# Experts of a mixture routed, scattered and run in two groups of 1,024 tokens, in one program part with the mixer behind them

## What was changed

Tokens are routed in two groups of 1,024, each with its own expert tiles (at most 2 x 1024 / 128 + 7 = 23, together 46). Group 0 is picked, ranked and scattered (16 indirect DMAs) ahead of group 1; 4 scatters of group 1 are issued ahead of the first tile and 12 between the stores of the first 18 tiles. The loads back are 3, 8, 12, 11 and 12 tiles. The router's and the shared expert's instructions are put in another order, and so are `root`, `mask` and the layer norms in front. The second bias is no longer a matmul: `b2_wide`, each expert's bias with the shared one's added, on all partitions, is added to the tile. The token's weights are applied when results are added to `X`, chunk by chunk, inside the retention stage. The next part is no part of its own: semaphores are cleared during tile 5, and `reused` holds the engines until then. The stacks `q_st` and `k_st` get their constant rows by 16 DMAs instead of GpSimd's memsets.

```diff
-        TOK = (6, 5)
+        TOK, NUM = (0, 1), (6, 5)
+        LOGIT, DOWN = (6, 5), (4, 6)
         V_STEP = 13
         SBANK = (2, 3, 4, 7)
...
+        NR_G = 2
+        NN = NT // NR_G
+        GTI = 2 * NTOK // NR_G // P + E - 1
+        NTI = NR_G * GTI
+        NSLOT = -(-NTI // TPC) * TPC
+        HOT_STEP, POS_STEP, TILE_STEP = 18, (30, 33), 37
+        LOADS = ((0, 3), (3, 11), (11, 23), (23, 34), (34, 46))
...
+        CLEAR_TILE = 5
+        xs_dram = nc.dram_tensor("xs_dram", [NSLOT * P, XW], F32).ap()
         y_dram = nc.dram_tensor("y_dram", [2 * NTOK + TPC * P, D], F32).ap()
 
...
-                sp.wait_ge(s3["sent0"], 16 * NT)
-                sp.wait_ge(s3["sent1"], 16 * NT)
-                for i in range(0, NTI + 1, TLOAD):
-                    sp.dma_start(xs[:, i:i + TLOAD], xs_dram[i * P:(i + TLOAD) * P].rearrange("(n p) d -> p n d", p=P)).then_inc(s3[f"xs_in{i // TLOAD}"], 16)
-                for i in range(NY):
-                    sp.wait_ge(s3[f"y_out{i}"], 16 * ((NTI - 1 - i) // NY + 1))
-                for c in range(NCH):
-                    sp.dma_start(y_tok[:, ts(c, TPC)], y_dram[2 * CH * c:2 * CH * (c + 1)].rearrange("(n p k) d -> p n (k d)", p=P, k=2)).then_inc(s3[f"y_in{c // 2}"], 16)
+                for i, (lo, hi) in enumerate(LOADS):
+                    if lo % GTI == 0:
+                        for j, rows in enumerate((NN // 2, NN // 2, NN)):
+                            sp.wait_ge(s3[f"sent{lo // GTI}_{j}"], 16 * rows)
+                    sp.dma_start(xs[:, lo:hi], xs_dram[lo * P:hi * P].rearrange("(n p) d -> p n d", p=P)).then_inc(s3[f"xs_in{i}"], 16)
...
+                def send(g, k, n):
+                    j = 2 if k else int(n >= NN * g + NN // 2)
+                    pool.indirect_dma_start(xs_dram[:, :], bass.IndirectOffsetOnAxis(pos_u[:, k, n:n + 1], 0), xr[:, n, :], None).then_inc(s3[f"sent{g}_{j}"], 16)
+
+                def scatter(g, m):
+
+                    k, n = m // NN, NN * g + m % NN
+                    if m == 0:
+                        pool.wait_ge(s3["xn_ready"], NN * (g + 1))
+                        pool.wait_ge(s3["route"], TILE_STEP * g + POS_STEP[0])
+                    if k and m % (NN // 2) == 0:
+                        pool.wait_ge(s3[f"sent{g}_{m // (NN // 2) - 2}"], 16 * NN // 2)
+                        row_ids(1, n, n + NN // 2)
+                        pool.wait_ge(s3["route"], TILE_STEP * g + POS_STEP[1])
+                    send(g, k, n)
+
+                row_ids(0, 0, NT)
...
+                for m in range(2 * NN):
+                    scatter(0, m)
+                for m in range(4):
...
-                    ids = xs[:].bitcast(U32)[:, i, D:D + 1]
-                    pool.indirect_dma_start(y_dram[:, :], bass.IndirectOffsetOnAxis(ids, 0), y_buf[i % NY][:], None).then_inc(s3[f"y_out{i % NY}"], 16)
+                    if i == CLEAR_TILE:
+                        pool.wait_ge(s2["v_ready"], NCH)
+                        clear(pool, used)
+                        pool.sem_inc(reused, 1)
+                    rows = xs[:].bitcast(U32)[:, i, D:D + 1]
+                    pool.indirect_dma_start(y_dram[:, :], bass.IndirectOffsetOnAxis(rows, 0), y_buf[i % NY][:], None).then_inc(s3[f"y_out{i % NY}"], 16)
+                    if i % 3 and i < 18:
+                        scatter(1, 4 + 2 * (i // 3) + i % 3 - 1)
...
+                def ranks(g):
+                    if g:
+                        pe.wait_ge(s3["route"], TILE_STEP * (g - 1) + 27)
+                    else:
+                        pe.wait_ge(s3["consts"], 3)
+                        pe.wait_ge(s3["xnT_ready"], NCH)
+                    pe.wait_ge(s3["route"], TILE_STEP * g + HOT_STEP)
+                    flat = hot[:].rearrange("p n e -> p (n e)")
+                    pe.matmul(PS[:, 7, 0:NN * E], tri[:], flat, start=True, stop=True)
+                    pe.matmul(PS[:, 7, NN * E:2 * NN * E], ones_sq[:], flat, start=True, stop=True).then_inc(s3["rank_ps"], 1)
+
+                turn_num(B - 2)
                 turn_x(0)
-                turn_num(B - 1)
-                turn_x(1)
+                values(B - 1)
                 pe.wait_ge(s3["ones_ready"], 2)
                 route_in(0)
+                turn_x(1)
+                turn_num(B - 1)
+                route_out(0)
+                route_in(1)
+                route_out(1)
                 pe.wait_ge(shared_in, 32)
                 up(0)
                 turn_x(2)
-                pe.wait_ge(s2["h_ready"], B - 1)
-                route_out(0)
-                route_in(1)
-                up(1)
-                route_out(1)
                 route_in(2)
                 turn_x(3)
                 route_out(2)
                 route_in(3)
+                up(1)
                 route_out(3)
                 down(0)
+                ranks(0)
                 up(2)
-                pe.wait_ge(s2["h_ready"], B)
                 down(1)
-                pe.wait_ge(s3["consts"], 3)
-                pe.wait_ge(s3["xnT_ready"], NCH)
-                pe.wait_ge(s3["route"], HOT_STEP)
-                flat = hot[:].rearrange("p n e -> p (n e)")
-                pe.matmul(PS[:, 7, 0:NT * E], tri[:], flat, start=True, stop=True)
-                pe.matmul(PS[:, 7, NT * E:2 * NT * E], ones_sq[:], flat, start=True, stop=True).then_inc(s3["rank_ps"], 1)
                 up(3)
+                ranks(1)
                 down(2)
                 down(3)
-                pe.wait_ge(s3["wgt_ready"], 1)
-                for c in range(NCH):
-                    if c:
-                        pe.wait_ge(s3["wgtT_ready"], c)
-                    for j in range(TPC):
...
+                def gate_exp(g):
+                    act.wait_ge(s3["route"], TILE_STEP * g + 2)
+                    act.activation(lg[:], lg[:], ACT.Exp).then_inc(s3["exp_ready"], 1)
+
...
+                def logits_top(g):
+
+                    dve.wait_ge(s3["lg_ps"], NCH // NR_G * (g + 1))
+                    lgp = PS[:, LOGIT[g], ts(g, NN * E)].rearrange("p (n e) -> p n e", e=E)
+                    step(dve.tensor_reduce(top[:], lgp, axis=AXX, op=ALU.max))
+                    step(dve.tensor_tensor(lg[:], lgp, bc(top), ALU.subtract))
+
+                def choose(g):
...
+                    step(dve.tensor_tensor(gap, top2[:], top[:], ALU.subtract))
...
+                    step(dve.tensor_tensor(hot[:], pick1[:], pick2[:], ALU.add))
+                    assert steps[0] == TILE_STEP * g + HOT_STEP
...
+                def positions(g):
+
+                    dve.wait_ge(s3["consts"], 4)
+                    dve.wait_ge(s3["rank_ps"], g + 1)
+                    got = PS[:, 7, 0:NN * E].rearrange("p (n e) -> p n e", e=E)
+                    row = lambda t: t[:].rearrange("p e n -> p (e n)")
...
+                    step(dve.scalar_tensor_tensor(beg_t[:], end_t[:], float(GTI * g), pad_t[:], ALU.add, ALU.subtract))
...
+                    for k, pick in enumerate((pick1, pick2)):
+                        step(dve.tensor_tensor(hit[:], hot[:], pick[:], ALU.mult))
+                        step(dve.tensor_reduce(pos_f[:], hit[:], axis=AXX, op=ALU.add))
+                        step(dve.tensor_copy(pos_u[:, k, ts(g, NN)], pos_f[:]))
+                        assert steps[0] == TILE_STEP * g + POS_STEP[k]
+                    step(dve.tensor_tensor(tile_cmp[:], tile_no[:].unsqueeze(2).broadcast_to([1, GTI, E]),
...
+                    assert steps[0] == TILE_STEP * (g + 1)
...
+                ln_rows(dve, s3, 1, xr)
+                square_sum(B - 2)
+                scale_add(B - 3)
+                square_sum(B - 1)
+                scale_add(B - 2)
+                stats3(2)
+                scale_add(B - 1)
+                logits_top(0)
+                stats3(3)
+                ln_rows(dve, s3, 2, xr)
+                ln_rows(dve, s3, 3, xr)
+                choose(0)
+                add_shared(0)
+                positions(0)
+                logits_top(1)
+                add_shared(1)
+                choose(1)
+                positions(1)
                 add_shared(2)
                 add_shared(3)
-                dve.wait_ge(s3["x_added"], NCH)
...
+                b2f = b2_wide[:].rearrange("p e (k d) -> p (e k) d", k=IC)
+
+                def tile_out(i, block):
                     dve.wait_ge(s3["t_down_ps"], i + 1)
                     if i >= NY:
                         dve.wait_ge(s3[f"y_out{i % NY}"], 16 * (i // NY))
-                    dve.tensor_scalar(y_buf[i % NY][:], PS[:, 4 + i % 2, 0:D], xs[:, i, D + 1:D + 2], None, ALU.mult).then_inc(s3["y_ready"], 1)
-
+                    dve.tensor_tensor(y_buf[i % NY].rearrange("p (k d) -> p k d", k=IC), PS[:, 4 + i % 2, 0:D].rearrange("p (k d) -> p k d", k=IC),
+                                      b2f[:, ds(block, IC), :], ALU.add).then_inc(s3["y_ready"], 1)
+
...
+            stage.close()
+
+            sems.close()
...
+            y_tok = loc("y_tok", [P, NT, 2 * D])
...
 
```

(175 more changed lines are left out.)

333 lines of the change are left out of this document (131 added, 202 removed).

## The computation

```python
def _L0_ffn_ref(x, Wr1, br1, Wr2, br2, Ws1, bs1, Ws2, bs2, We1, be1, We2, be2):
    I = 512; E = 8; K = 2
    xf = x.reshape(-1, Cc)
    logits = jax.nn.relu(xf @ Wr1 + br1) @ Wr2 + br2
    gates = jax.nn.softmax(logits, axis=-1)
    tg, ti = jax.lax.top_k(gates, K)
    tg = jax.nn.softmax(tg / K, axis=-1)
    out = jax.nn.silu(xf @ Ws1 + bs1) @ Ws2 + bs2          # shared expert
    for e in range(E):
        h = jax.nn.silu(xf @ We1[e] + be1[e]) @ We2[e] + be2[e]
        w = jnp.sum(tg * (ti == e), axis=-1)
        out = out + w[:, None] * h
...
x = x + _L0_ffn_ref(_layernorm(x, axis=-1), ...)
x = x + _L1_attn_ref(_layernorm(x, axis=-1), ...)           # retention over each sequence
```

## The kernel as it stood

| quantity | value |
|---|---|
| median of 3 runs | 795.54 us (791.65 to 798.24) |
| profiled execution, own time | 794.71 us |
| profiled execution, span | 792.5 us |
| TensorE matmul busy | 495.7 us (63%) |
| VectorE busy | 473.5 us (60%) |
| ScalarE busy | 285.8 us (36%) |
| GpSimd busy | 268.0 us (34%) |
| mean granted TensorE clock | 0.799 of full speed |

### Its profile

One profiled execution on the slowest core, in us unless ns is written; L12 is line 12 of the kernel. 1 busy time (PEld: TensorE's weight loads), 2 busy tenths in 40 slices (PEclk: granted clock), 3 DMA queues, 4 the chain that ended last, 5 costly groups with the idle time before them and its releaser, 6 DMA issues. The chain is left out here.

```text
span 792.5 us, 10794 instructions
## 1 busy us (share of the span) xinstructions
PE 495.7 (63%) x3522; PEld 344.6 (43%) x3522; DVE 473.5 (60%) x1058; ACT 285.8 (36%) x549; POOL 268.0 (34%) x318
## 2 busy tenths in 40 slices
PE   2389678782656898249995165444878777591007
PEld 2265577651434477239995023311334333240006
DVE  1766998942446453215552587567668783376984
ACT  1234000004544561015563110113556567267544
POOL 1600443451244307724553342452223211006700
PEclk9968998996675897659998587556889999796557
DMA  5650000002250201151113100122222200000001
GB/s 153 125 74 0 1 0 0 0 2 81 89 150 2 106 1 45 47 152 38 36 35 92 41 1 0 31 74 73 71 79 66 76 23 3 0 1 0 0 0 53
DMA packets 42510, 36.14 MB, mean 46 GB/s; under 512 B 5487, under 2 KB 37564, under 8 KB 42460
## 3 DMA queue, kind: packets, MB, share of 16 engines
q1 hardware_dynamic: 39676, 30.62, 14.2%
q0 software_dynamic: 2784, 4.89, 2.0%
HBM read 23.72 MB, written 11.58 MB: 45 GB/s over the span
## 5 line engine op out<-in xcount | busy, mean ns | idle before, releaser
L1888 DVE TENSOR_REDUCE neg_max<-PS 128x4 f32<-128x1024 f32 x64 | 76.5, 1222 | 28.9 <-PE PS L1565 28.2
L1753 ACT ACTIVATE pt<-PS 128x1024 f32<-128x1024 f32 x64 | 65.6, 1025 | 49.6 <-PE PS L1590 49.5
L1000 ACT ACTIVATE hid<-PS,b1T 128x128 f32<-128x128 f32 x156 | 44.7, 368 | 67.3 <-PE PS L841 67.3
L472 POOL TENSOR_TENSOR qs<-state,qT 128x1024 f32<-128x1024 f32 x16 | 38.0, 2387 | 83.8 <-DVE state L1082 67.1
L1082 DVE TENSOR_TENSOR_SCAN state<-rhoT,upd 128x256 f32<-128x256 f32 x64 | 54.8, 916 | 1.2
L561 POOL DMA_INDIRECT y_dram<-hid,xs x39 | 37.6, 965 | 49.9 <-DVE hid L1276 49.9
L638 PE MATMUL PS<-wo_rep,qs 128*128 128x128 f32 x256 | 38.0, 319 | 19.2 <-POOL qs L472 19.2
L305 DVE TENSOR_SCALAR xnw<-X,mv,rstd 128x128 f32<-128x128 f32 x80 | 31.4, 520 | 27.6 <-POOL rstd L337 21.3
L638 PEld LDWEIGHTS PS<-wo_rep,qs 128*128 128x128 f32 x256 | 36.7, 232 | 22.3 <-issue 22.3
L1601 PE MATMUL PS<-pt,v 128*32 128x256 f32 x512 | 43.1, 411 | 1.1 <-ACT avT L1759 0.6
L841 PE MATMUL PS<-hid 128*128 128x128 f32 x312 | 43.6, 285 | 0.0
(11 more groups left out here) (355 smaller groups left out, 1202.0 us busy)
## 6 DMA issues: line engine op xcount, KB each, us to landing
max_bc<-max_dram SPq DMA_DIRECT2D x8, 512.0 KB, 4.0
parts_dram<-qk_parts SPq DMA_DIRECT2D x8, 384.0 KB, 2.8
xs_dram<-pad_rows SPq DMA_DIRECT2D x4, 650.0 KB, 12.4
xs<-xs_dram SPq DMA_DIRECT2D x4, 650.0 KB, 7.3
w2a<-in_L_ffn_We SPq DMA_DIRECT2D x8, 256.0 KB, 5.4
w1a<-in_L_ffn_We SPq DMA_DIRECT2D x1, 2048.0 KB, 9.0
xs<-y_dram SPq DMA_DIRECT2D x4, 512.0 KB, 5.6
q_st<-parts_dram SPq DMA_DIRECT2D x16, 96.0 KB
```

What stands on the lines that cost most here:

```text
L472: pool.tensor_tensor(qs[g][:], state[g][:], qT[:, ds(b * T, T)].unsqueeze(1).broadcast_to([P, HALF, T]), ALU.mult).then_inc(s1[f"qs{g}"], 1)
L1000: act.activation(hid2[i % 2][:, k, :], PS[:, i % 2, ts(k, P)], ACT.Silu, bias=b1T[:, ds(now + k, 1)]).then_inc(s3["t_hid"], 1)
L1753: act.activation(pt[n % NPB][:], PS[:, 4:6, :].rearrange("p h (n t) -> p h n t", t=T), ACT.Exp).then_inc(s5["exp_ready"], 1)
L1888: dve.tensor_reduce(neg_max[:, :, :, g].rearrange("p n h -> p h n"), PS[:, ts(f % 2, HG), :].rearrange("p h (n t) -> p h n t", t=T), axis= ...
```

## Forecast, written ahead of the run

The prediction took a chain, not a compute engine, as the limit: experts wait until every token is scattered. It summed 33.5 - 13.3 - 4 + 8.5 - 4 - 2 = 18.7 us, so 795.5 becomes 777 us, 80% range 765 to 788.

## Measured

Change in run time: -3.9%.

| | median us | runs |
|---|---|---|
| kernel before | 793.6 (789.4 to 798.2) | 4 |
| kernel changed | 762.5 (761.7 to 765.0) | 4 |

The ratio is 0.9612, 95% interval 0.9549 to 0.9675: 3.9% faster, 31 us. The profiled executions differ by as much, 792.5 us of span against 760.5.

What follows compares the result with a forecast made beforehand.

Steps and rivals of the forecast that it cites:

- its picks can follow the last row normalization at 268.88: Router: group 0's picks can start after the last row normalization, whose time was taken as 268.88 us.
- First scatter: Before the scatters: with shared expert projections and rank matmuls still in front, the first scatter comes near 288.5 us.
- First scatter to first tile: Scatter stage: the sixteenth scatter near 309, then about 5.5 us instead of 6.5, first tile near 314.5 us.
- The tiles: Expert tiles: 7 more at 0.96 + 0.93 us add 13.3 us, and interleaved scatters add 4 us.
- The 4 us: First 18 tiles: GpSimd's 30 issues of 1.27 us against 18 tiles of 1.89 us add 4 us.
- way to no gain: Tile stream: the second group's 12 interleaved scatters stop it, 15.2 us instead of 4, and tile 23 waits; about 797 us.
- The groups as a whole: Routing: first tile needs 16 scatters, not 32, so starts 33.5 us earlier, against 13.3 and 4 us added.
- The handover to the next part: Behind the tiles: additions by chunk, the spread combine and no barrier take about 8.5 us off 17.2 us.
- the spread additions: Next part: the combine spread between its chunks gives back some 4 us.
- The start: Kernel start: loading the wider bias costs about 2 us.

## Afterwards

### Why the forecast was right in its direction and too small

The forecast was 777 us (765 to 788); the change measured 762.5. The main cause of the measured gain was not in its sum: the order of two kinds of work on GpSimd, the masks (`mask`) and the roots (`root`), in the cross attention in front of the router. In the old order they closed a ring: ScalarE's exponentials of a batch waited for its mask, VectorE did the sums of an earlier batch only behind the work on these exponentials, the root waited for the sums, and the next mask stood behind the root in GpSimd's program, though it did not wait for its input. That took 8.34 us a batch. With that order alone put into the old kernel, and all else as it was, the time fell by 23.3 us (798.5 to 775.1, ratio 0.9705), and the stage from 74.3 to 52.0 us; with the old order put back into the changed kernel the stage went from 55.2 to 73.8 us and the time from 762.5 to 777.1 (by the ratios to the kernel before beside each, 0.9612 and 0.9724, some 9 us).

- The step that failed: "its picks can follow the last row normalization at 268.88". That time was taken over from the trace of before as fixed. The diff moves `mask`, `root`, the layer norms and the last statistics, and that time depends on them; it came at 257.67, 11.2 us earlier, in spite of 8 us lost further in front. From the first mask to it the stage took 55.2 us instead of 74.3: 19.1 us that the sum had at nothing, without a reason, more than the 14.5 us by which the forecast missed. The old trace had the sign of it: in that stage ScalarE waited six times, 28.1 us in all, for GpSimd's masks, and behind all but the first of these waits stood a mask that had waited for nothing but its place in the queue.
- The Trainium skill, "PSUM — Partial Sum Buffer", section "Engine vs sequencer instructions", says that the queues of ScalarE, VectorE and GpSimd are strict FIFO (first in, first out). The trace agrees: in the old order each of the last five masks started only as the root in front of it ended (a mask at 244.35, the end of the root's last step at 242.69 + 1.70 = 244.39), and the profile shows no wait of it for its load; with the masks in front, two of them came 4.0 us apart instead of 8.3.
- First scatter: forecast 19.6 us behind the last row normalization, measured 22.9. Here the forecast gave 3.3 us too much. The picks of group 0 were ready early, with VectorE's last step on them at 262.60, but the rank matmuls that they feed stood behind the shared expert's projections in TensorE's program, and VectorE waited 13.25 us for the down projection, whose addition stands in front of the positions in its own. The forecast had named these projections and put them too low:

```profile
262.60 0.22 DVE L1232 TENSOR_TENSOR hot<-pick 128x64 f32<-128x64 f32 x1
...
272.13 3.84 PE L799 MATMUL PS<-ws,hid 128*128 128x128 f32 x32
275.80 0.33 PE L812 MATMUL PS<-hot,tri 128*128 128x64 f32 x2
...
276.07 0.69 DVE L1199 TENSOR_TENSOR X<-PS,X 128x512 f32<-128x512 f32 x1 [13.25 <-PE PS L799]
```

No run moved the projections, so what it would bring to put the rank matmuls in front of them is open.
- First scatter to first tile: forecast 26 us, measured 25.3. 16 scatters at 1.27 us and a small first load were read rightly.
- The tiles: forecast 17.3 us longer, measured 23.3. Seven more tiles at 1.9 us (13.3) hold. The 4 us were put down to GpSimd's 30 issues against 18 tiles; its stores did fall behind, tile 20's by 3.7 us (354.32 against 312.66 + 20 x 1.90), but the four buffers took that up, and TensorE kept its pace up to 350.6. What the issues did delay was the last scatter of group 1, at 350.48: the load of the second group's first tiles waits for it. So what came instead of the 4 us was a wait of 7.1 us for tile 23's load, which the forecast had only as its way to no gain, and the slower clock behind it: at a granted clock of 0.50 from 357.7 to 361.6 the next eight up matmuls took 1.92 us, such a group 1.06 further on at 1.00. With a smaller load the wait was 5.0 us.
- The groups as a whole: forecast 33.5 us earlier at the first tile for 17.3 us of tiles and stores, which reads as a clear gain for the split. In one group, with everything else of the change kept, the kernel took 761.2 us: no difference to be told from 762.5, and if either is faster it is the one with one group (ratio 0.9526 against 0.9612). 20.2 of the 23.9 us between first scatter and first tile are the groups' doing, and the longer tiles take them back.
- The handover to the next part: forecast 8.5 us less, measured 8.3. The next part was to lose 4 us to the spread additions; it took 2.4 less. GpSimd's memsets of `q_st` and `k_st` are gone from between its norms, but no run took that apart, so it is only argued.
- The start: forecast 2 us for the wider bias, measured 2.8, VectorE's wait for it ending at 29.20. The start of the first stage varies by some 1.5 us between profiles of the same code up to there (34.1 to 35.7 in four), so the sizes agree, and no more can be said.
- The 5.1 us between the start and the first mask are not the change's. The old kernel with the new mask order has the same code up to there, and takes 168.9 us (32.32 to 201.18) against 163.3 in the old kernel's profile; the changed kernel with a smaller load takes 163.3 (34.90 to 198.20) against 168.4. Between two executions of the same code the clock was at another level in this stretch, and one stage of it alone makes the 5.1 us, as the last section shows.

In sum, by the two profiles and with the 5.1 us set aside: the stage of the masks -19.1, in front of the first scatter -7.1, the groups' two sides -23.9 and +23.3, the handover -8.3, the start +2.8, the rest -4.8.

### What to carry to other kernels

Before a time of the old trace is used as the start of a sum, ask whether the diff reorders anything that leads up to it, on any engine, and read that stage's waits too. When an engine's queue holds both work that is ready early and work that closes a chain, the early work goes in front by as many steps as its buffers allow (with three buffers, the masks that went in front of the first root waited up to 4.2 us for their loads): here the reordering of five masks and roots on GpSimd was worth 23 us in the old kernel, and the restructuring of routing into two groups nothing that could be measured. Where a split trades an earlier start against more padded work, both sides have the same size soon: make the variant that keeps all but the split.

### What the runs showed of the hardware

The same instructions at the start ran at either clock level from one execution to the next. The matmuls of the key projection (128x512, in pairs) in the profile of before, which took 1.10 and 1.15 us for the second and third pair:

```profile
37.09 2.07 PE L583 MATMUL PS<-xnT,wT 128*128 128x512 f32 x2 [0.68 <-ACT xnT L872]
42.15 1.10 PE L583 MATMUL PS<-xnT,wT 128*128 128x512 f32 x2
46.29 1.15 PE L583 MATMUL PS<-xnT,wT 128*128 128x512 f32 x2
52.10 2.05 PE L583 MATMUL PS<-xnT,wT 128*128 128x512 f32 x2
```

and in the old kernel with only the masks reordered, whose code is the same up to there:

```profile
38.09 2.07 PE L584 MATMUL PS<-xnT,wT 128*128 128x512 f32 x2 [0.68 <-ACT xnT L873]
44.77 2.05 PE L584 MATMUL PS<-xnT,wT 128*128 128x512 f32 x2
51.49 2.05 PE L584 MATMUL PS<-xnT,wT 128*128 128x512 f32 x2
58.20 2.06 PE L584 MATMUL PS<-xnT,wT 128*128 128x512 f32 x2
```

From the first pair to the fourth it is 15.0 us in one and 20.1 in the other, which is the whole 5.1 us. In the changed kernel they are as slow (2.07, 2.05, 2.06, 2.06), and the granted clock from 34.1 to 56.0 us is 0.50, the 1.2 GHz level; in the profile of before it is 0.87 from 31.3 to 53.0, mostly the 2.4 GHz level. The changed kernel with the smaller load, again the same code up to there as the changed kernel, had its second and third pair at 1.10 and 1.14 us. The Trainium skill, "TensorE: Matmul & The Clock Gate", section "What's actually happening", has these two levels, and the same code got one or the other here. For the reordered copy of the old kernel the clock column reads 1.00 in a stretch in which the pairs take 2.05 us, so in that stretch the durations say more than the column. The level is worth 5.1 us between two profiles, a sixth of the 32 us by which the profiles of before and changed differ.
